# In the last softmax of a four-layer graph network, a chunk's rows are handed on right after its sums instead of one chunk later

## The edit

On DVE the loop becomes ahead(c), sums(c), add what is left, then queue chunk c's own rows. These are added during ahead(c+1) and sums(c+1): two in the scans of ahead, one at its end, four in the scans of sums. On ACT the exps of chunk n+1 no longer come before the rows of chunk n but in the middle of them: ahead of the copy of the fourth quad and of the hidden layer of the third. In chunk 0, which has three quads, they too come ahead of the hidden layer of the third. No arithmetic is added or taken away.

```diff
-        def two_steps(n, first, second):
+        def two_steps(n, first, second, halfway=None):
 
             for j in range(len(STREAM[n]) + 1):
                 at = STREAM_AT[n] + j
+                if j == 3 and halfway:
+                    halfway()
                 if j < len(STREAM[n]):
                     first(at, STREAM[n][j])
                 if j:
...
-                def rows_of(n):
-                    two_steps(n, lambda at, q: copy_turn(at, at % 2), lambda at, q: hidden(at, at % 2))
+                def late_exps():
+                    act.wait_ge(exp_ready, NC + 1)
+                    for part in late[1:3]:
+                        act.activation(part, part, ACT.Exp).then_inc(exp_done, 1)
+
+                def rows_of(n, halfway=None):
+                    two_steps(n, lambda at, q: copy_turn(at, at % 2), lambda at, q: hidden(at, at % 2), halfway)
 
                 exps(0)
-                exps(1)
-                rows_of(0)
-                for n in range(1, NC):
-                    if n + 1 < NC:
-                        exps(n + 1)
-                    else:
-                        act.wait_ge(exp_ready, NC + 1)
-                        for part in late[1:3]:
-                            act.activation(part, part, ACT.Exp).then_inc(exp_done, 1)
-                    rows_of(n)
+                for n in range(NC - 1):
+                    rows_of(n, lambda: exps(n + 1))
+                late_exps()
+                rows_of(NC - 1)
                 rows_of(NC)
                 normed[0] = NC
...
                 for words in decay_from:
                     link(v.memset(words[:, 0, :], 0.0))
-                ahead(0)
-                sums(0)
-                ahead(1)
-                for c in range(1, NC):
-                    if c + 1 < NC:
-                        ahead(c + 1)
-                    if c == 1:
-                        add_rows(0)
+                for c in range(NC):
+                    ahead(c)
                     sums(c)
                     add_all()
                     if c < NC - 1:
                         add_rows(c)
```

## What the kernel has to compute

```
dst, src = edge_index
edge_msg = relu(x[src]) + 1e-7
m = segment_max(beta * edge_msg, dst)
e = exp(beta * edge_msg - m[dst])
alpha = e / segment_sum(e, dst)[dst]
h = segment_sum(edge_msg * alpha, dst)
h = relu(h @ W1 + b1) @ W2 + b2          # 32 -> 64 -> 32
out = x + h
```

## Where the time went without the edit

| what | us |
|---|---|
| median of 3 runs (lowest, highest) | 1764.58 (1764.26, 1766.9) |
| the profiled execution's own time | 1764.71 |
| its span | 1763.0 |
| POOL busy | 1226.3 (70%) |
| DVE busy | 999.0 (57%) |
| PE busy | 529.0 (30%) |
| ACT busy | 173.2 (10%) |
| last layer: start of one chunk's reciprocal to the next, chunks 1, 2, 3 and 4 | 32.9 each |
| a product's end to the next one's inside a chunk, PE | 3.5 |
| from the end of a `share` to the chunk's first product being added | 4.8 |
| ahead(1) on DVE, first to last instruction | 1465.34 to 1473.98 |
| sums(0) to its share's end, 64 scans | 1453.30 to 1465.19 |
| sums(1) to its share's end, with 3 adds | 1484.17 to 1500.79 |
| end of chunk 6's share | 1655.06 |
| `first_columns`, first instruction | 1659.21 |

### Profiler output for the unedited kernel

The page is one execution under the profiler, slowest core; times in us unless marked ns, Lnnn a source line. Parts: engine busy times, 40 slices in busy tenths (PEclk is TensorE's granted clock), DMA queues, the critical chain, the costliest instruction groups (busy, mean ns, idle before and its releaser), DMA issues.

```text
span 1763.0 us, 10655 instructions
## 1 busy us (share of the span) xinstructions
PE 529.0 (30%) x1800; PEld 254.2 (14%) x1800; DVE 999.0 (57%) x2686; ACT 173.2 (10%) x358; POOL 1226.3 (70%) x1193
## 2 busy tenths in 40 slices
PE   0001499000002446264372012540000001665560
PEld 0000122000000112022120011320000001444340
DVE  3077799322213569399898887473311029888710
ACT  0000000122000000000000122340000001222110
POOL 5777776788777777773063567778777771777775
PEclk9999999555555555555555556775555555555555
DMA  1220211689511111110010402202010021100000
GB/s 39 61 62 13 55 29 32 224 330 352 192 13 15 17 13 19 14 13 7 12 74 0 154 11 86 86 7 98 9 26 17 10 84 35 31 23 22 11 13 10
DMA packets 55742, 102.15 MB, mean 58 GB/s; under 512 B 25507, under 2 KB 45258, under 8 KB 50299
## 3 DMA queue, kind: packets, MB, share of 16 engines
q0 software_dynamic: 37712, 19.31, 7.7%
q1 hardware_dynamic: 9872, 42.93, 6.4%
q10 hardware_dynamic: 8090, 39.23, 5.7%
HBM read 43.82 MB, written 58.53 MB: 58 GB/s over the span
## 4 chain that ended last, share of the span: by engine, by line
POOL 55%; issue 19%; DVE 17%; PE 4%; DMA 2%; POOLq 2%; ACT 1%; DVEq 0%; SPq 0%
POOL rows L970 16%; POOL x_dst_rows L970 12%; POOL buf_ab L970 11%; POOL out_x L976 6%; POOL h_table L976 5%; DVE x_ring L1610 2%; DVE wide_c L1615 2%; POOL key_t L970 2%; POOL level_table L976 2%; DVE x_dst_rows L1933 1%; PE ps_o L2403 1%; POOLq L970 1%; PE ps_o L2401 1%; POOL key_i L970 1%; PE ps_o L2398 1%
## 5 line engine op out<-in xcount | busy, mean ns | idle before, releaser
L976 POOL DMA_INDIRECT out_x<-rows,tail_index x196 | 199.5, 1018 | 98.3 <-issue 59.0
L970 POOL DMA_INDIRECT rows<-edge_rows,row_index x196 | 220.6, 1126 | 64.7 <-issue 59.4
L970 POOL DMA_INDIRECT buf_ab<-in_x,src_raw x196 | 199.1, 1016 | 69.6 <-issue 69.6
L970 POOL DMA_INDIRECT x_dst_rows<-nodes_x,dst_index x196 | 197.4, 1007 | 59.7 <-issue 59.7
L2333 PE MATMUL ps_u<-bond_rows,w_t 32*128 32x512 f32 x392 | 150.6, 1132 | 168.8 <-DVE x_ring L1610 99.3
L970 POOL DMA_INDIRECT x_dst_rows<-x_table,hot x90 | 91.1, 1012 | 63.6 <-DMA x_table<-buf_ab 36.4
L1610 DVE TENSOR_TENSOR x_ring<-ps_u,rows 128x1024 f32<-128x1024 f32 x98 | 115.4, 1218 | 5.9 <-PE ps_u L2333 2.0
L1615 DVE TENSOR_REDUCE wide_c<-x_ring 128x64 f32<-128x1024 f32 x98 | 114.4, 1208 | 0.0
L976 POOL DMA_INDIRECT h_table<-x_dst_rows,hot x90 | 89.3, 992 | 36.1 <-issue 27.1
L2419 PE MATMUL ps_o<-hot 128*128 128x391 f16 x392 | 98.3, 341 | 5.5 <-DVE hot L1339 1.5
L1337 DVE TENSOR_SCALAR hot<-lo_iota,src_lo 128x782 f16<-128x782 f16 x196 | 86.4, 441 | 0.5 <-DVE whole_next L1332 0.3
(11 more groups left out here) (446 smaller groups left out, 1467.9 us busy)
## 6 DMA issues: line engine op xcount, KB each, us to landing
nodes_x<-wide_c ACTq DMA_DIRECT2D x11, 1171.5 KB, 5.6
x_ring<-in_x ACTq DMA_DIRECT2D x6, 1136.0 KB, 5.3
out_x<-x_ring ACTq DMA_DIRECT2D x6, 1136.0 KB, 5.7
y_table<-x_ring SPq DMA_DIRECT2D x8, 784.0 KB, 8.4
buf_ab<-h_table SPq DMA_DIRECT2D x4, 1568.0 KB, 8.3
buf_ab<-in_x ACTq DMA_DIRECT2D x5, 1136.0 KB, 5.3
out_x<-buf_ab ACTq DMA_DIRECT2D x5, 1136.0 KB, 5.8
edge_rows<-buf_ab SPq DMA_DIRECT2D x7, 700.0 KB, 3.1
```

The source lines that it names most:

```text
L970: gp.indirect_dma_start(out=to, out_offset=None, in_=table, in_offset=bass.IndirectOffsetOnAxis(ap=rows_at, axis=0), bounds_check=table.sh ...
L976: gp.indirect_dma_start(out=table, in_=of, in_offset=None, out_offset=bass.IndirectOffsetOnAxis(ap=rows_at, axis=0), bounds_check=table.sh ...
```

## A guess before measuring

POOL bounds the kernel before; after, a chain of 37.8 us a chunk delays chunk 6's scatters to near 1705 instead of 1695.54. About 9.6 us later gives 1774.5 us, range 1768 to 1781.

## Timing with the edit

The kernel needs nearly the same time, 0.32% more.

The kernel after takes 1769.56 us (median of 8 runs, 1767.78 to 1771.25), the kernel before in the same comparison 1764.17 us (8 runs): ratio 1.0032, 95% interval 1.0021 to 1.0043. The change makes the kernel about 5.4 us slower (3.7 to 7.6 us by the interval). The profiled execution took 1769.96 us, its span is 1768.2 us.

A forecast was written before the change was run, and what follows sets the result against it.

The forecast's parts named there:

- what bounds the layer before is POOL, fed almost without a gap: Last layer before the change: POOL scatters 196 columns from 1488.30, 1.29 us each; DVE's 32.9 us a chunk runs ahead.
- POOL's start 17 us sooner brings nothing but 3 us at chunk 1: Chunks 0 and 1: POOL starts near 1471.5, scatters 12 columns, starves some 16 us, begins chunk 1 near 1504.
- the chain through a chunk becomes 37.8 us: Each later chunk: sums begin 16.5 us after the last share instead of 11.7, making 37.8 us a chunk.
- chunk 6's scatters start near 1705: POOL at chunk 6: share ends near 1686.6, scatters start near 1705 instead of 1695.54, the last 44 back to back.
- the forecast's 9.6: End of the last layer: chunk 6's scatters, and so the kernel's end, come about 9.6 us later.
- the 17.3 taken: DVE at chunk 6: first_columns to the first add takes 17.3 us, as before.
- The four terms ahead of the sums: DVE before sums: second product's add +8.1, end of ahead +3.4, exps 1.9, copy, hidden layer and third product 2.9 us.
- The 1686.6: End of chunk 6's share on DVE: 1497.6 + 5 x 37.8, instead of 1655.06 before.
- The way to the other side: Exps and product waits hide inside DVE's work, POOL streams from 1504: 1762 us; chances 0.08 faster, 0.08 within 0.2%.

## Afterwards

### Why the kernel became slower, and why the forecast was right in kind and too large in size

**The main cause.** The last layer's rows go out in chunks of 28 columns: a chain of DVE, ACT and PE makes a chunk's rows, and POOL scatters them. The change lengthened the chain until it, and no longer POOL's scatters, set the time at which the last full chunk, chunk 6, could start. Before, the chain took 32.9 us a chunk and POOL 37.8 (188.9 us for five chunks, from 1506.67 to 1695.54), so chunk 6's first add, at 1676.51, was 18 us early and POOL never waited for it. After, ACT takes the next chunk's exps ahead of the hidden layer of this chunk's third quad (a quad is 4 columns), and the exps wait for DVE to finish the next chunk's maxima. DVE then waits for that quad's product before it starts the sums, 4.5 us in each of chunks 2 to 6. A chunk takes 37.4 us, chunk 6's first add comes at 1699.90, and POOL idles 10.56 us for it; the scatters start at 1700.98 instead of 1695.54, and the kernel went from 1764.17 to 1769.56 us. With nothing but the exps moved behind that hidden layer on ACT, a chunk took 34.2 us, the gap before chunk 6 was gone, and the kernel took 1756.16 us.

Chunk 6's first add came 23.4 us later than before. Four chunks at 4.5 us more are 18.0 of it. The step from chunk 5 to chunk 6 is another 14.8: it took 22.6 us before (reciprocals at 1625.57 and 1648.18), because no later chunk had its maxima taken meanwhile, and 37.4 after. Chunk 1 was 5.6 us sooner, and chunk 5's last adds, which stood behind chunk 6's share before, gave back 4.0. A share is the division at the end of a chunk's sums, and the reciprocal is its middle instruction.

**Step: what bounds the layer before is POOL, fed almost without a gap.** Right. With 10 of the 196 scatters left out (their rows are then missing in the output), the kernel before took 1749.72 us instead of 1764.7; with the same 10 left out the kernel after did not move, 1769.78 against 1769.56.

**Step: POOL's start 17 us sooner brings nothing but 3 us at chunk 1.** Right. POOL started at 1469.34 instead of 1488.30, scattered 12 columns and stood still for 15.77 us; chunk 1 followed at 1501.08 instead of 1506.67. That is 5.6 us sooner, of which 1.9 are an earlier start of the whole layer in this execution (see below), so 3.7 are the change's. When only chunk 0's rows were handed on early and all later chunks kept the old order, POOL also started 17 us sooner than before, and the kernel took 1769.54 us, because chunk 1 started 5.05 us later than before.

**Step: the chain through a chunk becomes 37.8 us, since the second product's add, end of the maxima, exps, hidden layer and product stand in line.** The mechanism was right, each link in its place: measured from the last share's end, the maxima are done at 11.35 us, the exps at 13.2, the product at 15.8, and the sums begin at 16.0, where 16.5 was forecast. The chunk took 37.4 us. The forecast also said that chunk 6's maxima would no longer be done early, and gave that chunk 37.8 us too: right, it took 37.4 us where it had taken 22.6. Chunk 1's share, which the forecast put 32.4 us behind chunk 0's, came after 31.9.

**Step: chunk 6's scatters start near 1705, the kernel takes 1774.5 us.** Too late by 4.2 us (1695.54 and the forecast's 9.6 make 1705.1, against 1700.98), and this is the part that was mis-sized. 2.0 us of it are five chunks at 0.4 us each and 0.5 us are chunk 1, less 0.2 us by which the stretch from `first_columns` to the first add was longer than the 17.3 taken. The remaining 1.9 us do not come from the new order: chunk 0's reciprocal started at 1460.19 in this execution and at 1462.04 in the one of the kernel before. The stretch up to there is the same work in the same order, and the difference is already there some 40 us ahead of it: a scatter of POOL to `h_table`, behind a wait of 1.88 us for a DMA, came at 1420.89 here and at 1422.75 there. In the other runs the reciprocal started at 1459.94 (old order, ten scatters less), 1462.00 (only chunk 0's rows early), 1459.67 (the exps moved) and 1459.74 (new order, ten scatters less), so it varies by some 2 us whatever the order of the last layer; why is open. Counted from that instruction, chunk 6's first scatter came after 233.5 us before and after 240.8 us with the change, 7.3 us later, where the forecast had 9.6. The medians of 8 runs differ by 5.4 us, with an interval of 3.7 to 7.6 that holds 7.3 too, but not 9.6.

**The forecast's sums.** Some do not close, each by little. The four terms ahead of the sums add up to 16.3 us and not 16.5; with four products at 3.5 and 7.6 us of share that makes 37.9 us a chunk and not 37.8. POOL's 188.9 us for five chunks are 37.8 each and not 37.7, so the forecast's own chain was as long as POOL's and not longer. POOL's wait before chunk 1 would be 17 us by its times (1471.5, 15.4 and 1504), not 16. The 1686.6 and 17.3 us make 1703.9, and the 1.1 us from the add to the scatter are not named; they measured 1.08. And 1764.6 with 9.6 is 1774.2, not 1774.5.

**The way to the other side: the chunk stays under POOL's 37.7 us and the kernel takes 1762 us.** Its condition came true, its time did not. 37.4 us is just below POOL's 37.8 (which holds one pause of 2.95 us; without it 37.2). But this way had overlooked that a chain as long as POOL's is not enough: chunk 6's rows can't follow directly on its share. They stand behind the reads of the carries and the share of the first 16 columns, 17.5 us from the first instruction of `first_columns` (1682.40) to the first add (1699.90), and this stretch is hidden only if the chain has run ahead of POOL by then. With 34.2 us a chunk it had: chunk 6's first add at 1680.51, its scatter at 1686.67.

In the new order ACT stood still for 5.51 us ahead of the exps of chunks 1 to 6; in chunk 1 the hidden layer's input had been ready for the last 2.7 us of it (1503.97 to 1506.64), and ACT still took the exps first, as the program has them. The Trainium skill, "TensorE: Matmul & The Clock Gate", section "Step-by-step: what each phase is for", says that TensorE is the only engine that reorders anything, and there only the loads of weights. This trace agrees: neither ACT's ready hidden layer nor DVE's sums, whose exps were done at 1508.40 while DVE waited for the product until 1511.03, moved ahead of what was in front of them.

### What to carry to other kernels

When a slow serial engine is fed chunk by chunk, work out for each chunk the period of the chain that feeds it beside its own, and remember the longer stretch that may come at the end: the feeder must be faster by enough to have that stretch in hand when it arrives. An early first item is worth nothing if the second one isn't early too. And where one in-order engine serves two consumers, put an instruction that waits for a late producer behind the one whose input is ready: here this order alone was worth 13.4 us (1769.56 to 1756.16, from two comparisons in which the kernel before took 1764.17 and 1764.7).

### What the runs showed of the hardware

Most of POOL's scatters start 1.29 us after the one before (0.98 us busy, 0.30 us "issue"; 168 of 195 in the kernel before), and some take up to 0.8 us longer: five chunks of 28 took 188.9 us, 1.35 us each with the one pause that follows. Once in the last layer POOL pauses for 2.9 us with nothing that the profile shows: before the 114th of its scatters in all six kernels, at times from 1633.76 to 1647.74. It goes with the count of its scatters and not with the time. What it is, no run here shows.
